# A softmax row by one transposition and shuffles, rows of 1/Z and of the norms by a DRAM line

### What is the reference?

```python
h = jnp.maximum(_layernorm(x), 0.0)
# layer 0
q = einsum('c,bcn->bn', wq, h); k = einsum('c,bcn->bn', wk, h)
scores = q[:, None, :] + k[:, :, None]
scores = where(scores > 0, scores, 0.01 * scores)
att = softmax(scores, axis=-1)
agg = einsum('bcn,bmn->bcm', h, att)
x = x + relu(einsum('oc,bcm->bom', adj, agg) + bm[None, :, None])
# layer 1
h = jnp.maximum(_layernorm(x), 0.0)
z_l, z_g, v = h @ W_lang.T, h @ W_grav.T, h @ W_V.T
zn = z_l / maximum(norm(z_l), 1e-8)
A_l = maximum(zn @ zn.T, 0) * not_eye
A_g = exp(-d2(z_g) / (2 * sigma**2)) * not_eye
K = w_l * row_stochastic(A_l * adj) + (1 - w_l) * row_stochastic(A_g * adj)
x = x + (K @ v) @ W_O.T
```

### Which lines change?

Row v: ScalarE's exponential writes the column block of four 32 times over into 128 columns, one transposition turns it, so that partition 32g + j holds chunk j of the row in every group of 32 partitions, and four shuffles on VectorE, each of which gives lane j to all 32 lanes of its group, write the row of 512 straight from PSUM. Rows of 1/Z (from pair 1 on) and of the norms (all pairs but the last): one transposition of the 128 x 4 block gives 4 x 128, ScalarE copies that to SBUF, one transfer writes it to a line in DRAM, and a second one reads the line back broadcast to 128 partitions. `rz_row` has a buffer for each matrix of a pair. The order of the blocks is changed on all engines, in the start, the loop and the end; the last four stores are halves of a matrix, and the loads at the start stand in another order.

```diff
             def columns(p, b):
                 act.wait_ge(s_arg, 2 * p + b + 1)
-                act.activation(col_v[:, b], k_pos[:, b], ACT.Exp, scale=SLOPE - 1.0)
+                act.activation(col_v[:, b].rearrange("p (r j) -> p r j", j=NB), k_pos[:, b:b + 1].to_broadcast([128, 128 // NB, NB]),
+                               ACT.Exp, scale=SLOPE - 1.0)
-            def v_rows(p, b):
-                act.wait_ge(s_vt, 2 * p + b + 1)
-                act.wait_ge(s_pf, 8 * p + 4 * b)
-                copy(v_row[:], L0_BANK[1][:]).then_inc(s_vrow, 1)
...
+            def rz_copy(p, b):
                 act.wait_ge(s_rzt, 2 * p + b + 1)
-                act.wait_ge(s_y, 4 * p + 2 * b)
-                copy(rz_row[:], L0_BANK[1][:]).then_inc(s_rz, 1)
+                act.wait_ge(s_rzline[b], 16 * p - 16)
+                copy(rz_turned[:, b], L0_BANK[1][0:NB, 0:128]).then_inc(s_rzcol, 1)
+            def rn_copy(i):
+                act.wait_ge(s_bc, i + 1)
+                act.wait_ge(s_rnline, 16 * i)
+                copy(rn_turned[:], ROW_BANK[0:2 * CB, 0:128]).then_inc(s_rncol, 1)
...
-            def v_to_row(p, b):
+            def v_turn(p, b):
                 pe.wait_ge(s_cols, 2 * p + b + 1)
-                for j in range(NB):
-                    mm = column_to_row(L0_BANK[1][:, j * 128:(j + 1) * 128], col_v[:, b, j:j + 1])
-                mm.then_inc(s_vt, 1)
+                pe.transpose(L0_BANK[1][:, 0:128], col_v[:, b], ident[:]).then_inc(s_vt, 1)
+            def rz_turn(p, b):
+                pe.wait_ge(s_zinv, 2 * p + b + 1)
+                pe.wait_ge(s_vrow, 2 * p + b + 1)
+                pe.transpose(L0_BANK[1][0:NB, 0:128], z_inv[:, b], ident[:]).then_inc(s_rzt, 1)
+            def rn_turn(i):
+                pe.wait_ge(s_rn, 2 * i + 2)
+                pe.wait_ge(s_zlo, 8 * i + 8)
+                pe.transpose(ROW_BANK[0:2 * CB, 0:128], r_norm[:].rearrange("p b t -> p (b t)"), ident[:]).then_inc(s_bc, 1)
...
+            def spread(row, turned):
+                for j in range(NB):
+                    last = dve.stream_shuffle(row[:, j * 128:(j + 1) * 128], turned, [j] * 32)
+                return last
+            def v_spread(p, b):
+                dve.wait_ge(s_vt, 2 * p + b + 1)
+                dve.wait_ge(s_pf, 8 * p + 4 * b)
+                spread(v_row, L0_BANK[1][:, 0:128]).then_inc(s_vrow, 1)
...
+            def rz_out(p, b):
+                sp.wait_ge(s_rzcol, 2 * p + b - 1)
+                sp.wait_ge(s_rz[b], 16 * p)
+                sp.dma_start(rz_line[b].rearrange("(j p) -> j p", p=128), rz_turned[:, b]).then_inc(s_rzline[b], 16)
+            def rz_back(p, b):
+                sp.wait_ge(s_rzline[b], 16 * p)
+                sp.wait_ge(s_y, 4 * p)
+                sp.dma_start(rz_row[:, b], rz_line[b:b + 1].to_broadcast([128, N])).then_inc(s_rz[b], 16)
+            def rn_out(i):
+                sp.wait_ge(s_rncol, i + 1)
+                sp.wait_ge(s_rows, 16 * i)
+                sp.dma_start(rn_line[0].rearrange("(j p) -> j p", p=128), rn_turned[:]).then_inc(s_rnline, 16)
+            def rn_back(i):
+                sp.wait_ge(s_rnline, 16 * i + 16)
+                sp.wait_ge(s_mrn, 2 * i)
+                sp.dma_start(rows[:].rearrange("p b n -> p (b n)"), rn_line.to_broadcast([128, 2 * C])).then_inc(s_rows, 16)
```

The second half of TensorE's step, where the order changes most:

```diff
+                adj_h(p, 1, 2)
+                adj_h(p, 1, 3)
                 gram_lang(i, 0, True)
-                adj_h(p, 1, 2)
                 k_transpose(i - 1, 1)
-                adj_h(p, 1, 3)
+                q_row(p, 1)
+                v_block(i, 2)
+                v_turn(p, 1)
+                mix(i - 1, 1, 4 * p + 2, True)
                 z_grav(i, 0)
+                gram_lang(i, 1, True)
+                total(p, 1)
+                z_grav(i, 1)
+                rz_turn(p, 1)
                 other_lang(i, 0)
-                q_row(p, 1)
-                mix(i - 1, 1, 4 * p + 2, True)
-                v_to_row(p, 1)
-                v_block(i, 2)
-                gram_lang(i, 1, True)
-                z_grav(i, 1)
                 z_grav(i, 2)
-                total(p, 1)
-                z_grav(i, 3)
-                other_lang(i, 1)
-                rz_to_row(p, 1)
-                v_block(i, 3)
                 attend(i, p, 1, 0, True)
                 attend(i, p, 1, 1, True)
-                rows_of(i)
+                z_grav(i, 3)
+                v_block(i, 3)
+                other_lang(i, 1)
+                rn_turn(i)
                 gram_grav(i, 0)
```

More of the change, by code:

```diff
@@ L6, in adjacency_two_layer_kernel @@
 def adjacency_two_layer_kernel(nc: bass.Bass, x, adj, adj_ext, bm, w_lang, w_grav, w_v, w_o_t,
-                               gate_logit, log_sigma, out):
+                               gate_logit, log_sigma, out, rz_line, rn_line):
     fp32, fp32r = mybir.dt.float32, mybir.dt.float32r
@@ L260, in start @@
                 load_weight(3, 0)
+                load_adj()
                 load_weight(0, 1)
-                load_weight(3, 1)
                 ahead_load(1, 0)
                 ahead_load(1, 1)
+                rz_out(1, 0)
+                load_scalars()
+                rz_back(1, 0)
                 ahead_load(2, 0)
+                rz_out(1, 1)
+                rz_back(1, 1)
+                rn_out(0)
                 ahead_load(2, 1)
+                rn_back(0)
             def step(i, ahead):
@@ L273, in step @@
                 store(i - 1, 1)
+                rz_out(p, 1)
+                rz_back(p, 1)
+                rn_out(i)
+                rn_back(i)
                 if ahead:
@@ L279, in last @@
                 store(PAIRS - 2, 1)
-                store(PAIRS - 1, 0)
-                store(PAIRS - 1, 1)
+                store_half(PAIRS - 1, 0, 0)
+                store_half(PAIRS - 1, 0, 1)
+                store_half(PAIRS - 1, 1, 0)
+                store_half(PAIRS - 1, 1, 1)
             run(start, step, last)
-            sp.wait_ge(s_stored[0], 16 * PAIRS)
-            sp.wait_ge(s_stored[1], 16 * PAIRS)
+            sp.wait_ge(s_stored[0], 16 * PAIRS + 16)
+            sp.wait_ge(s_stored[1], 16 * PAIRS + 16)
         @block.gpsimd
@@ L551, in start @@
                 ae_high()
-                h_make(0, 0)
                 weight_high(2, 0)
                 weight_high(2, 1)
+                h_make(0, 0)
                 ha_high(0, 0, 0)
                 ha_high(0, 0, 1)
+                ha_high(0, 0, 2)
+                weight_high(1, 0)
+                tl_high(0)
+                columns(0, 0)
                 h_make(0, 1)
[L558 to L561, removed]
+                weight_high(1, 1)
                 p_high(0, 0, 0)
-                weight_high(0, 0)
                 p_high(0, 0, 1)
-                tl_high(0)
-                weight_high(3, 0)
                 tl_high(1)
-                ha_high(0, 0, 3)
                 tl_high(2)
                 p_high(0, 0, 2)
-                weight_high(1, 1)
+                weight_high(3, 0)
+                weight_high(0, 0)
+                weight_high(0, 1)
+                ha_high(0, 0, 3)
                 p_high(0, 0, 3)
-                tl_high(3)
-                rz_rows(0, 0)
-                weight_high(0, 1)
+                rz_rows(0)
                 weight_high(3, 1)
@@ L591, in start @@
-                gate_exps()
                 p_high(0, 1, 3)
                 tg_high(0)
+                rz_rows(1)
                 h_make(1, 0)
-                rz_rows(0, 1)
+                ha_high(1, 0, 0)
                 h2_make(0, 0)
-                ha_high(1, 0, 0)
+                ha_high(1, 0, 1)
+                tg_high(1)
+                columns(1, 0)
+                ha_high(1, 0, 2)
+                tg_high(2)
+                ha_high(1, 0, 3)
                 ht_high(0, 0)
-                tg_high(1)
+                h2_make(0, 1)
@@ L600, in start @@
+                wov_high(3)
+                h_make(1, 1)
+                tg_high(3)
                 ht_high(0, 1)
[L601 to L604, removed]
                 ht_high(0, 2)
[L606 to L609, removed]
                 p_high(1, 0, 0)
                 p_high(1, 0, 1)
-                ha_high(1, 0, 3)
-                h_make(1, 1)
@@ L614, in start @@
-                v_high(0, 0, False)
+                p_high(1, 0, 2)
+                rz_copy(1, 0)
+                ht_high(0, 3)
+                p_high(1, 0, 3)
+                ha_high(1, 1, 0)
+                ha_high(1, 1, 1)
+                ha_high(1, 1, 2)
                 z_high(0, 0, 0, s_zl)
-                p_high(1, 0, 2)
-                p_high(1, 0, 3)
+                columns(1, 1)
                 z_high(0, 0, 1, s_zl)
                 z_high(0, 0, 2, s_zl)
-                rz_rows(1, 0)
@@ L621, in start @@
-                ha_high(1, 1, 0)
-                ha_high(1, 1, 1)
+                ha_high(1, 1, 3)
+                p_high(1, 1, 0)
+                v_high(0, 0, False)
```

(139 more changed lines are left out.)

415 lines of the change are left out of this document (196 added, 219 removed).

### Where does the old version spend its time?

How to read it: one execution, slowest core, us unless ns; L and a number is a source line. 1 busy time by engine, 2 the same in 40 slices (tenths; PEclk the granted TensorE clock), 3 DMA queues, 4 the chain that set the end, 5 groups by cost and what they waited for, 6 DMA issues and landing times.

```text
span 1140.2 us, 19850 instructions
## 1 busy us (share of the span) xinstructions
PE 1112.4 (98%) x6576; PEld 975.7 (86%) x6576; DVE 917.8 (80%) x2753; ACT 592.9 (52%) x1166; POOL 301.5 (26%) x361
## 2 busy tenths in 40 slices
PE   5999999999999999999999999999999999999996
PEld 4878889888888888888888888988888898888885
DVE  6987888878888787888878888887888888797745
ACT  5554446555465555536556454654645465554523
POOL 3232214223222322213233221322322142232100
PEclk9999999999999999999999999999999999999999
DMA  6000011010101101011100101101110100100000
GB/s 207 20 19 20 20 38 38 20 38 19 56 20 38 38 20 38 19 38 38 38 33 24 39 19 38 39 20 38 38 38 20 38 38 20 38 21 37 1 37 38
DMA packets 20661, 39.67 MB, mean 35 GB/s; under 512 B 1488, under 2 KB 2128, under 8 KB 20560
## 3 DMA queue, kind: packets, MB, share of 16 engines
q1 hardware_dynamic: 20560, 38.41, 10.0%
HBM read 21.63 MB, written 16.78 MB: 34 GB/s over the span
## 4 chain that ended last, share of the span: by engine, by line
PE 96%; DVE 2%; ACT 1%; issue 0%; DMA 0%; POOL 0%; ACTq 0%; POOLq 0%; DVEq 0%
PE bank L752 29%; PE bank L754 28%; PE bank L753 28%; PE bank L758 3%; PE bank L904 2%; PE bank L837 2%; PE bank L815 2%; PE bank L932 1%; DVE ht_lo L1149 0%; DMA x_in<-x_dram 0%; DVE bn L1162 0%; DVE kt_lo L1149 0%; ACT h L448 0%; DVE h_lo L1149 0%; DVE hab L1186 0%
## 5 line engine op out<-in xcount | busy, mean ns | idle before, releaser
L315 POOL TENSOR_TENSOR p_sum<-p_f 128x512 f32<-128x512 f32 x32 | 42.4, 1326 | 464.3 <-DVE p_f L1219 464.3
L752 PE MATMUL bank<-ht_hi,z_hi 128*128 128x256 f32 x512 | 147.3, 288 | 0.0
L754 PE MATMUL bank<-ht_hi,z_lo 128*128 128x256 f32 x512 | 144.8, 283 | 0.0
L753 PE MATMUL bank<-ht_lo,z_hi 128*128 128x256 f32 x512 | 144.7, 283 | 0.0
L389 ACT ACTIVATE z_hi<-bank 128x512 fp32r<-128x512 f32 x128 | 74.6, 596 | 61.6 <-PE bank L754 59.9
L752 PE MATMUL bank<-wov_hi,ht_hi 128*128 128x512 f32 x256 | 105.9, 414 | 0.0
L752 PE MATMUL bank<-p_hi,ha_hi 128*128 128x512 f32 x256 | 101.6, 397 | 0.0
L754 PE MATMUL bank<-wov_hi,ht_lo 128*128 128x512 f32 x256 | 100.6, 393 | 0.0
L754 PE MATMUL bank<-p_hi,ha_lo 128*128 128x512 f32 x256 | 99.9, 390 | 0.0
L753 PE MATMUL bank<-wov_lo,ht_hi 128*128 128x512 f32 x256 | 99.8, 390 | 0.0
L753 PE MATMUL bank<-p_lo,ha_hi 128*128 128x512 f32 x256 | 99.6, 389 | 0.0
(11 more groups left out here) (160 smaller groups left out, 3169.5 us busy)
## 6 DMA issues: line engine op xcount, KB each, us to landing
x_in<-x_dram SPq DMA_DIRECT2D x32, 512.0 KB, 3.7
out_dram<-keep SPq DMA_DIRECT2D x32, 512.0 KB, 2.8
p_f<-w_lang_dram SPq DMA_DIRECT2D x2, 512.0 KB, 9.0
keep<-w_v_dram SPq DMA_DIRECT2D x2, 512.0 KB, 8.8
x<-w_o_t_dram SPq DMA_DIRECT2D x2, 512.0 KB, 8.3
h<-w_grav_dram SPq DMA_DIRECT2D x2, 512.0 KB, 10.1
k_f<-adj_ext_dram SPq DMA_DIRECT2D x1, 258.0 KB, 4.0
adjz<-adj_dram SPq DMA_DIRECT2D x1, 256.0 KB, 9.7
```

The costliest lines, as they stand in the source:

```text
L315: pool.tensor_tensor(p_sum[:], p_f[:, 0], p_f[:, 1], ALU.add).then_inc(s_part, 1)
L752: pe.matmul(o, a_hi, b_hi, start=first, stop=False)
L753: pe.matmul(o, a_hi, b_lo, start=False, stop=False)
L754: return pe.matmul(o, a_lo, b_hi, start=False, stop=last)
```

### How fast was the old version?

| | |
|---|---|
| time, median of 3 runs | 1142.64 us (1141.77 to 1142.99) |
| profiled execution: time, span | 1142.12 us, 1140.2 us |
| TensorE matmul busy | 1112.4 us (98%) |
| VectorE busy | 917.8 us (80%) |
| ScalarE busy | 592.9 us (52%) |
| GpSimd busy | 301.5 us (26%) |
| TensorE's share of the chain that ended last | 96% |
| matmul records of `column_to_row` (L758) | 128 for v, 128 for 1/Z, 64 for the norms, 32 for q_top |
| TensorE's longest waits in all | 12.3 us for the first h_lo, 3.1 us for kt_lo, 2.5 us for col_b |
| TensorE without work in the last 20.2 us | 9.2 us |

### Did it help?

The kernel now needs 0.9% less time.

| | before | after |
|---|---|---|
| time, median of 6 runs each | 1142.43 us | 1131.3 us (1128.51 to 1135.48) |
| ratio, 95% interval | | 0.991 (0.9889 to 0.9931) |
| profiled execution: time, span | 1142.12, 1140.2 us | 1131.36, 1129.5 us |
| TensorE matmul records | 6576 | 6345 |
| one of the 13 steps of the loop | 67.33 us | 66.36 to 66.41 us in 8 of them, 66.49 to 67.43 in the others |

A forecast was written before the change was run, and what follows sets the result against it. TensorE was taken to bound the kernel where the change acts. From 1142.6 us, 26 were taken off (25 for 231 transpositions, perhaps 1 for start and last stores) and 1 us of new waits allowed: 1117.5 us, range 1113 to 1126.

The forecast's parts named there:

- the direction: Whole kernel: faster, chance 0.93; within 0.2% had 0.03 and slower 0.04.
- What bounds the kernel: Steady stretch: TensorE, busy 70.00 of 70 us, so a removed instruction saves its own slot if no operand comes late.
- The price of a slot: TensorE's groups of four transpositions: about 0.11 us each, so 231 fewer save 25 us.
- The shuffles: VectorE, four added for each row v: 0.63 to 2.5 us for the four, 20 to 80 us over 32 rows.
- The thinnest slack: Row v of the second matrix, turn to total: about 8.5 us of TensorE work against a 5.9 to 7.8 us chain.
- 2 us of lateness at the worst: Row v's chain with slow shuffles: 2 us late in each of 14 steps, 28 us, time about 1145 us.
- The transfers: 1/Z rows: two in series, about 2.8 us each, expected hidden behind both attend products (5.5 us) and more.
- The start: Reordered start of the kernel: together with the halved last stores worth perhaps another 1 us saved.
- 1 us of new waits: Whole kernel: allowance of 1 us added to the time after the 26 us of savings.

### Why was the prediction wrong?

The prediction was 1117.5 us, in a range of 1113 to 1126. The time is 1131.3, so the direction was right and the size was not: 11 us of 25.

**The main cause.** The slots of the 231 transpositions were won in full, 25.2 us. In return TensorE lost 15.3 us: 8.7 us to new waits of 0.67 us in each of the 13 steps of the loop, 4.3 us in the start, and 2.3 us in steps where an x load came late. The waits in the steps belong to the new order of the blocks. With row v alone by one transposition and shuffles, the kernel took 1140.1 us in the old order (steps of 67.19 us) and 1153.6 us in the new one (67.80). With row v put back as four transpositions and the new order kept, each step still exceeded the sum of its slots by 0.70 us. Yet the old order is no way out: with all parts of the change in it the time was 1157.2 us, and VectorE stood idle 70.8 us in all for the row of 1/Z. The late steps have another cause, the place of the x load in the queue; for the start none was isolated.

**What bounds the kernel: right before, half of it after.** The prediction's step was that TensorE is full, so that a slot taken out shortens the run by itself as long as no operand comes late. It named the condition and looked at it for one operand, row v. With row v alone and the old order, 0.65 us was freed in each step and 0.14 came through (1140.1 us against 1142.0 for the kernel before, not told apart). There `z_lo`, an operation of VectorE that z_lang needs, had 0.68 us of slack; the shuffles ahead of it made it 0.48 us later, and the freed slots brought TensorE 0.33 us earlier. TensorE at 70.00 of 70 us said that nothing came late, and not by how little.

**The price of a slot: right.** 0.11 us for each transposition was forecast. With row v put back as four transpositions and a copy, in the new order, the kernel took 1142.3 us, 11.0 more, for 96 slots that come to 10.5.

**The shuffles: their price right.** 0.63 to 2.5 us were given for the four, and they take 0.84 us of VectorE's time, 0.21 from start to start:

```profile
673.41 0.30 DVE L1271 STREAM_SHUFFLE v_row<-bank 128x128 f32<-128x128 f32 x1
...
673.62 0.31 DVE L1271 STREAM_SHUFFLE v_row<-bank 128x128 f32<-128x128 f32 x1
```

The Trainium skill, VectorE: DVE Perf Modes, section "The perf-mode tier table", gives this operation about 2400 ns for 2048 elements at its only speed, in proportion some 0.15 us for 128, as an estimate; the trace has 0.21 us, somewhat more. In the new order they cost the steps nothing: with 90 of the 128 shuffles left out the ordinary steps stayed at 66.4 us.

**The thinnest slack: the wrong place.** The prediction named the way from row v to its total, and gave it 2 us of lateness at the worst. TensorE waited for p_sum, the sum that the total reads, 0.8 us in the whole run, all of it in the start. The waits stand where it did not look: at the head of a step, where VectorE takes 2.1 us of statistics ahead of the copies that free adj_h's banks (0.26 us, and 0.17 behind it), and between k_transpose and mix, where a chain of 2.06 us has 1.8 us of other work beside it (0.22 us). With those statistics taken over 8 columns of a constant tile, which leaves the result meaningless, the steps fell to 65.97 us, 0.40 less, and only 0.27 us above the sum of slots. Moved a few blocks back instead, whole, they cost 17 us more. The wait ahead of mix is read from the trace; no run took it away.

**The transfers: half right.** Two transfers of 2.8 us were forecast, and hidden. They take 1.16 us for the 2 KB out and 3.1 us (1/Z) or 3.8 us (norms) for the 256 KB back, 4.2 us from the copy to the row. The Trainium skill, DMA: Bandwidth & Descriptors, section "Anatomy of one DMA — SWDGE (gpsimd) path", has a fixed cost of about 2.0 us for a transfer issued from GpSimd; these are issued by SyncE, and the short one is done in 1.16 us. The 1/Z rows are hidden, as VectorE never waits for rz_row. The reason given, that both attend products lie behind each turn, was not enough: what differed between the orders is how soon ScalarE copies the turned block, 0.31 us behind the turn in the new order and mostly 3.9 or 4.5 us in the old one, where VectorE waited. The row of the norms is not hidden from GpSimd, which waited for it 15 times of 15, 44.8 us in all; no wait of TensorE in the loop was found behind it. And the prediction did not ask what stands behind the transfers in the queue. With the x load issued ahead of the norm line the steps were even, at 66.4 us, where five of 13 had been 0.1 to 1.1 us longer; the time of 1130.7 us is not told apart from 1131.3.

**The start: wrong in sign.** It was to give part of 1 us and cost 4.3. Up to q_top of pair 2 TensorE was without work for 19.3 us, before for 16.5, at a granted clock of 0.99 over the first 130 us in both profiles. What in it costs how much was not taken apart; part of it is seen as waits of TensorE for q_top (3.2 us in all, before 0.6) and wov_lo (1.9 us, before none). The halved last stores gave 1.1 us.

**The term that failed** is "1 us of new waits": it measured 11 us in the loop (8.7 in ordinary steps, 2.3 in late ones), and the start, which was to bring something, cost 4.3.

### What carries over to other kernels?

A full TensorE shows that its operands come in time, not how early. Before the saving of a slot is counted, look at each block behind it for the distance between the end of its last operand and its own start, before the change and with the saving taken off; where that distance is shorter than what is saved, the slot turns into a wait. Add what the change puts ahead of that operand on its own engine: here 0.68 us of slack would have borne either shift and not both. A round trip that moves a step off a busy engine is paid for in the order that hides it, so cost the new order with its queue, and not the instructions alone. (How long the copy waits behind its turn, and which load stands behind the transfers, decided it here.)

### What was not expected of the hardware?

**The granted clock in the start differs from run to run with the same instructions.** In the run with the statistics at the head of a step made light, a change that acts from pair 2 on, TensorE was busy 3.13 of 4 us from 28 to 32 us and 4.00 from 32 to 36, and the clock granted in the latter was 0.50, the lower of its two levels, 1.2 GHz:

```profile
28.00:32.00 4.00, 3.13 (x20) 2.91 (x20) 3.75 (x11) 4.00 (x6) 3.00 (x2) 0.76 0.00 0
32.00:36.00 4.00, 4.00 (x10) 3.10 (x10) 3.61 (x5) 1.64 (x3) 0.00 (x0) 0.50 0.01 4
```

The kernel after, with the same instructions there, had the full clock in both:

```profile
28.00:32.00 4.00, 3.14 (x19) 2.47 (x19) 3.87 (x10) 4.00 (x7) 2.16 (x2) 1.00 0.00 0
32.00:36.00 4.00, 4.00 (x23) 3.56 (x24) 4.00 (x6) 0.76 (x1) 0.00 (x0) 1.00 0.02 4
```

It had been lowered there too, but earlier and for less time: 0.70 from 20 to 24 us and 0.87 from 24 to 28, against 0.91 and 0.67. Over whole runs of the kernel after the fastest, 1128.51 us, had a clock of 0.998, and the slowest, 1135.48 us, one of 0.992; but one of 1134.02 us had 0.997, so the clock is not all of the spread. The kernel before lay within 2.3 us. The new start has more holes in TensorE's first 80 us, 18.9 us without work against 16.5; that these are why its clock falls more often is a guess.

**Less work on VectorE, and TensorE's waits for it stay.** Leaving out 19 us of shuffles changed no ordinary step of the new order, though VectorE was busy for 85% of the span. The chains that TensorE waits for there hold no shuffle: they start at the last gram and at k_transpose. In the old order, where `z_lo` stands behind the shuffles, the same four held it up.
